# Running the second attention and the second mixture as one program per engine, with the attention's last batch finished between the mixture's first quarter units

## The edit

The two blocks become one. The attention's function now returns one function per engine and one per step of the finish. In the mixture's block each engine first runs its part of the attention, without the last batch's finish. The steps of that finish are then called inside the mixture's program: ScalarE's copies before the first weight conversion, the reciprocal before the low weights, the quotient between the second and the third power on GpSimd, the exponential, elu, transposes and addition at quarters 5, 6, 7 and 8. The loads of the mixture's weights are issued at the start of the attention. For this the weights and the small buffers lie behind the attention's in SBUF, while the mixture's large buffers share room with the attention's. Waits on the attention's additions stand ahead of the uses of x and of the PSUM banks.

```diff
@@ -803,15 +803,17 @@
     def __init__(self, k, scr):
         self.scr = scr
         a = Arena(k)
-        self.pm = a.take([8, N])
         self.ctx, self.den, self.r_rows, self.low, self.lone32 = [a.take([N]) for _ in range(5)]
         self.r_in, self.r_out = a.take([HS]), a.take([HS])
         self.tens = a.take([P], BF16)
+        self.finish_end = a.at
+        self.pm = a.take([8, N])
         self.begin = a.at
         self.rows = a.take([2, H, N])
         self.v = a.take([2, N])
         self.fb = a.take([2, N])
         self.small = a.take([2, C * H + D])
+        self.end = a.at
         self.edge = k.masks[:, :, :]
         self.edge_loaded = k.sem("h_edge_loaded")
         self.loaded = [k.sem(f"h_loaded{u}") for u in range(2)]
@@ attention1 @@
-    with nc.Block() as block:
-        @block.sync
-        def _(sp):
-            sp.sem_inc(den_stored, 16)
...
-            def last():
-                reciprocals(B - 1, U_LAST)
-                sp.wait_ge(pv_done, C * B + 2)
-                experts_next.load(sp)
-
-            Peeled.run(sp, body, last)
...
+    def sync(sp):
+        sp.sem_inc(den_stored, 16)
+        experts_next.load(sp)
+
...
+        Peeled.run(sp, body, lambda: reciprocals(B - 1, U_LAST))
+
+    def gpsimd(pool):
+        nc.gpsimd.tensor_copy(lone32, k.lone[:])
+        nc.gpsimd.memset(tens, float(C)).then_inc(tens_ready, 1)
+        pool.wait_ge(tens_ready, 1)
+
+        def body(b, u, _):
+            if not is_first(b):
+                quotient(pool, b - 1)
+
+        Peeled.run(pool, body, lambda: None)
+
+    def quotient(pool, b):
+        pool.wait_ge(copied, 2 * b + 2)
+        pool.wait_ge(rec_loaded, 64 * b + 64)
+        nc.gpsimd.tensor_tensor(ctx[:], ctx[:], r_rows[:], ALU.mult).then_inc(quot_done, 1)
+
...
+    def tensor(pe):
...
+        Peeled.run(pe, body, lambda: None)
+
+    def turn(pe, b, u):
+        pe.wait_ge(elu_done, b + 2)
+        for i in range(C):
+            last = nc.tensor.transpose(k.bank2(4 * u)[:, i * P:(i + 1) * P], ctx[:, i * P:(i + 1) * P], k.ident[:])
+        last.then_inc(turned, 1)
+
+    def vector(dve):
+        dve.sem_inc(added, 2)
+        dve.sem_inc(elu_done, 1)
...
+        Peeled.run(dve, body, lambda: None)
+
+    def reciprocal(dve, b):
+        dve.wait_ge(den_loaded, 16 * b + 16)
+        nc.vector.reciprocal(r_out[:], r_in[:]).then_inc(recip_done, 1)
+
+    def elu(dve, b):
+        dve.wait_ge(exp_done, b + 1)
+        nc.vector.scalar_tensor_tensor(out=ctx[:], in0=low[:], scalar=-1.0, in1=ctx[:],
+                                       op0=ALU.add, op1=ALU.max).then_inc(elu_done, 1)
+
+    def add(dve, b, u):
+        dve.wait_ge(turned, b + 2)
+        x = k.x[:, bass.ds(b * C, C), :].rearrange("p c f -> p (c f)")
+        nc.vector.tensor_tensor(x, k.bank2(4 * u), x, ALU.add).then_inc(added, 1)
+
+    def scalar(act):
+        with act.Fori(0, B // 2 - 1) as pair:
+            for u in range(2):
+                copies(act, 2 * pair + u, u)
+                exponential(act, 2 * pair + u)
+        copies(act, B - 2, 0)
+        exponential(act, B - 2)
+
+    def copies(act, b, u):
+        act.wait_ge(pv_done, C * b + C + 2)
+        act.wait_ge(den_stored, 16 * b + 16)
+        nc.scalar.copy(den[:], k.bank2(4 * u + 2)).then_inc(copied, 1)
+        act.wait_ge(turned, b + 1)
+        nc.scalar.copy(ctx[:], k.bank2(4 * u)).then_inc(copied, 1)
+
+    def exponential(act, b):
+        act.wait_ge(quot_done, b + 1)
+        act.wait_ge(elu_done, b + 1)
+        nc.scalar.activation(low[:], ctx[:], ACT.Relu, scale=-1.0).then_inc(low_done, 1)
+        act.wait_ge(low_done, b + 1)
+        nc.scalar.activation(low[:], low[:], ACT.Exp, scale=-1.0).then_inc(exp_done, 1)
+
+    return {
+        "sync": sync, "gpsimd": gpsimd, "tensor": tensor, "vector": vector, "scalar": scalar,
+        "quotient": lambda pool: quotient(pool, B - 1), "turn": lambda pe: turn(pe, B - 1, U_LAST),
+        "reciprocal": lambda dve: reciprocal(dve, B - 1), "elu": lambda dve: elu(dve, B - 1),
+        "add": lambda dve: add(dve, B - 1, U_LAST), "copies": lambda act: copies(act, B - 1, U_LAST),
+        "exponential": lambda act: exponential(act, B - 1),
+        "added": lambda eng, b: eng.wait_ge(added, b + 3), "valued": lambda eng: eng.wait_ge(pv_done, C * B + 2)}
...
@@ -1734,9 +1735,11 @@
 
     HIDDEN = 512
 
-    def __init__(self, k):
+    def __init__(self, k, attention):
         t = k.t
+        self.attention = attention
         self.arena = a = Arena(k)
+        a.at = attention.end
         self.K = self.HIDDEN // P
         self.w1 = a.take([self.HIDDEN])
@@ -1760,7 +1763,7 @@
             sp.dma_start(dst, src).then_inc(self.loaded, 16)
 
 
-def experts1(k, ex, scr, out):
+def experts1(k, ex, scr, out, before):
 
     nc = k.nc
     a = ex.arena
@@ -1773,14 +1776,12 @@
     SEG_UNITS, SEG_BATCHES = SEG_TILES // T, SEG_TILES // G
 
     w1 = a.take([2, HIDDEN], F16)
+    wg = a.take([2, K, E], F16)
     stats = a.take([G, 6])
     tmp = a.take([3, G])
     mean, ve, rs, offset = a.take([2, G]), a.take([2, G]), a.take([2, G]), a.take([2, G])
-    xn = a.take([XN, G, D])
     xT = a.take([2, 2, T * P], F16)
-    wg = a.take([2, K, E], F16)
     h32 = a.take([2, T * P])
-    h = a.take([2, 2, K, T * P], F16)
     l = a.take([2, G, E])
     expl = a.take([2 * G, E])
     at = a.take([G, E])
@@ -1798,12 +1799,18 @@
     below = a.take([E, E])
     passed = a.take([SORTED, E])
     owner = a.take([SORTED])
+    a.at = 0
+    back = a.take([SEG_TILES, D])
     xb = a.take([2 * XGROUP, D])
+    yb = a.take([2 * XGROUP, D])
+    hb = a.take([2, HIDDEN])
+    assert a.at <= ex.attention.finish_end
+    a.at = ex.attention.finish_end
+    xn = a.take([XN, G, D])
+    h = a.take([2, 2, K, T * P], F16)
     wb = a.take([SLOTS, HIDDEN + D])
     xbT = a.take([3, 2, P], F16)
-    hb = a.take([2, HIDDEN])
-    yb = a.take([2 * XGROUP, D])
-    back = a.take([SEG_TILES, D])
+    assert a.at <= ex.attention.end
 
     at_ = [0]
 
@@ -1848,6 +1855,7 @@
     TILES = SEGS * SORTED
     QUARTERS = FIRST + 4 * SEG_UNITS * SEGS + 7
     XGROUPS = -(-SORTED // XGROUP)
+    EXP_AT, ELU_AT, TURN_AT, ADD_AT = 5, 6, 7, 8
     ADDS = ((FIRST + 34, 1), (FIRST + 52, 2), (FIRST + 62, 2))
     DONE_AT = {}
 
@@ -1887,6 +1895,8 @@
     with nc.Block() as block:
         @block.sync
         def _(sp):
+            before["sync"](sp)
+            before["added"](sp, B - 1)
             for s in range(SEGS):
                 sp.wait_ge(table_step, TABLE_STEPS * (s + 1))
@@ -1912,6 +1922,8 @@
 
         @block.gpsimd
         def _(pool):
+            before["gpsimd"](pool)
+
             def power(g):
                 pool.wait_ge(ln_step, LN_STEPS * (g + 1))
@@ -1937,7 +1949,10 @@
                         out=back[:, i_t % SEG_TILES, :], out_offset=None, in_=scr.sorted_y,
                         in_offset=bass.IndirectOffsetOnAxis(ap=place_i[:, i_t:i_t + 1], axis=0)).then_inc(gathered[b % 2], 16)
 
-            for g in range(4):
+            for g in range(2):
+                power(g)
+            before["quotient"](pool)
+            for g in range(2, 4):
                 power(g)
             for s in range(SEGS):
@@ -1954,6 +1969,8 @@
 
         @block.tensor
         def _(pe):
+            before["tensor"](pe)
+            before["added"](pe, B - 2)
             pe.wait_ge(ex.loaded, 16 * len(ex.loads))
             nc.tensor.matmul(k.ps[:, H_BANKS[0], :], ones, ex.w1, start=True, stop=True).then_inc(cols_summed, 1)
@@ -2044,6 +2061,10 @@
                         hidden_tile(n)
                     if 1 <= n <= TILES:
                         output_tile(n - 1)
+                if quarter == TURN_AT:
+                    before["turn"](pe)
+                if quarter == FIRST - 1:
+                    before["added"](pe, B - 1)
                 if m < UNITS:
                     hidden(m, j)
@@ -2055,6 +2076,8 @@
 
         @block.scalar
         def _(act):
+            before["scalar"](act)
+            before["copies"](act)
             act.wait_ge(w_step, 2)
             nc.scalar.activation(w1[:, 0, :], ex.w1, ACT.Identity, scale=WS).then_inc(w_high, 1)
@@ -2137,6 +2160,8 @@
                     x_high(m + 1)
                 if j == 3 and m % SEG_UNITS == 0 and 1 <= m // SEG_UNITS <= SEGS:
                     exponentials(m // SEG_UNITS - 1)
+                if quarter == EXP_AT:
+                    before["exponential"](act)
                 if quarter in DONE_AT:
                     deliver(DONE_AT[quarter])
@@ -2144,6 +2169,8 @@
         def _(dve):
             tt, stt, ts = nc.vector.tensor_tensor, nc.vector.scalar_tensor_tensor, nc.vector.tensor_scalar
             red = nc.vector.tensor_reduce
+
+            before["vector"](dve)
 
             def fold_bias():
@@ -2161,6 +2188,8 @@
 
             def statistics(g, part):
                 base = LN_STEPS * g
+                if part == 0:
+                    before["added"](dve, g)
```

(101 more changed lines are left out.)

## The program it belongs to

```python
def _L1_gnn_ref(x, adj, W, a):
    ...
    Wh = jnp.einsum('bnf,hfd->bhnd', x, W)
    ...
    e = ei[:, :, :, None] + ej[:, :, None, :]
    e = jnp.where(e > 0, e, ALPHA * e)
    e = jnp.where(adj[None, None] > 0, e, MASK_VAL)
    att = jax.nn.softmax(e, axis=-1)
    h = jnp.einsum('bhij,bhjd->bhid', att, Wh)
    h = h.transpose(0, 2, 1, 3).reshape(B, N, H * hs)
    return jax.nn.elu(h)

def _L1_ffn_ref(x, W1, b1, Wg, bg, Wd, bd):
    ...
    H = jax.nn.gelu(xf @ W1 + b1, approximate=False)
    probs = jax.nn.softmax((H @ Wg + bg) / TEMP, axis=-1)
    assign = jnp.argmax(probs, axis=-1)
    out = jnp.zeros_like(xf)
    for e in range(Wd.shape[0]):
        y = H @ Wd[e] + bd[e]
        sel = (assign == e)[:, None]
        out = out + jnp.where(sel, probs[:, e:e + 1] * y, 0.0)
    return out.reshape(orig_shape)
...
x = x + _L1_gnn_ref(_layernorm(x, axis=-1), adj, L1_gnn_W, L1_gnn_a)
x = x + _L1_ffn_ref(_layernorm(x, axis=-1), L1_ffn_W1, L1_ffn_b1, L1_ffn_Wg, L1_ffn_bg, L1_ffn_Wd, L1_ffn_bd)
```

## The kernel as it stood

| | before |
|---|---|
| median of three runs | 1875.68 us |
| profiled execution, its own time | 1884.61 us |
| its span | 1882.8 us |
| TensorE busy | 1528.4 us (81%) |
| VectorE busy | 1337.9 us (71%) |
| ScalarE busy | 818.1 us (43%) |
| GpSimd busy | 463.3 us (25%) |
| TensorE, VectorE, ScalarE busy in 1437 to 1464 us (attention) | 20.21, 25.74, 1.93 us of 27 |
| the same in 1500 to 1530 us | 6.52, 9.89, 7.69 us of 30 |
| the same in 1560 to 1600 us (mixture) | 28.95, 26.75, 28.64 us of 40 |

### Profiler output for the unedited kernel

How to read it: one execution, slowest core, us unless ns; L and a number is a source line. 1 busy time by engine, 2 the same in 40 slices (tenths; PEclk the granted TensorE clock), 3 DMA queues, 4 the chain that set the end, 5 groups by cost and what they waited for, 6 DMA issues and landing times. The chain is left out here.

```text
span 1882.8 us, 37286 instructions
## 1 busy us (share of the span) xinstructions
PE 1528.4 (81%) x14130; PEld 804.8 (43%) x14202; DVE 1337.9 (71%) x2672; ACT 818.1 (43%) x1275; POOL 463.3 (25%) x469
## 2 busy tenths in 40 slices
PE   5769999999999399999999566788777547899882
PEld 3522222222222156666666451222222124688882
DVE  6636777777777678888887578999998556544432
ACT  2466666666666154444444260001000057565441
POOL 2340000000000125555555410200002114306434
PEclk9889999999999799999999778989999867899996
DMA  8543433333333550000000171222320120446684
GB/s 279 223 160 85 118 108 109 108 108 108 108 108 75 182 201 2 1 2 2 1 2 2 74 268 42 82 81 96 114 101 13 32 65 31 155 156 193 224 281 137
DMA packets 130165, 199.36 MB, mean 106 GB/s; under 512 B 35824, under 2 KB 83760, under 8 KB 128464
## 3 DMA queue, kind: packets, MB, share of 16 engines
q1 hardware_dynamic: 106928, 179.02, 28.9%
q10 hardware_dynamic: 18976, 9.70, 1.8%
q0 software_dynamic: 4096, 8.40, 1.5%
HBM read 109.50 MB, written 57.41 MB: 89 GB/s over the span
## 5 line engine op out<-in xcount | busy, mean ns | idle before, releaser
L655 ACT ACTIVATE arena<-ps 128x1024 f32<-128x1024 f32 x256 | 248.2, 1022 | 189.8 <-PE ps L582 189.8
L1242 DVE SCALAR_TENSOR_TENSOR arena<-arena,masks 128x1024 f32<-128x1024 f32 x256 | 316.6, 1307 | 8.8 <-PEq L1194 5.3
L1211 PE MATMUL ps<-arena 128*32 128x512 f32 x2048 | 247.4, 629 | 72.6 <-DVE arena L1242 72.6
L674 DVE TENSOR_SCALAR arena<-arena 128x1024 f32<-128x1024 f32 x256 | 170.1, 676 | 91.8 <-ACT arena L655 90.3
L1496 ACT ACTIVATE arena<-ps 128x512 f16<-128x512 f32 x256 | 152.1, 595 | 172.1 <-PE ps L1426 170.4
L1462 PEld LDWEIGHTS ps<-arena 128*128 128x128 f16 x3072 | 191.1, 98 | 60.1 <-DVE arena L1601 5.0
L1426 PE MATMUL ps<-arena 128*128 128x512 f16 x768 | 208.4, 382 | 6.4 <-DVE arena L1601 6.2
L1462 PE MATMUL ps<-arena 128*128 128x128 f16 x3072 | 210.9, 219 | 1.4 <-DVE arena L1601 0.7
L1601 DVE SCALAR_TENSOR_TENSOR arena<-ps,arena 128x512 f16<-128x512 f32 x256 | 172.4, 685 | 55.4 <-ACT arena L1496 54.6
L1714 POOL TENSOR_TENSOR arena<-arena 128x512 f32<-128x512 f32 (+2 forms) x192 | 157.1, 818 | 158.9 <-DVE arena L1660 148.2
L1211 PEld LDWEIGHTS ps<-arena 128*32 128x32 f32 x2048 | 62.9, 115 | 250.7 <-issue 130.2
(11 more groups left out here) (227 smaller groups left out, 2251.7 us busy)
## 6 DMA issues: line engine op xcount, KB each, us to landing
arena<-rec_rows SPq DMA_DIRECT2D x256, 128.0 KB, 2.7
arena<-arena SPq DMA_DIRECT2D x92, 320.0 KB, 3.0
arena<-gat_rows SPq DMA_DIRECT2D x8, 2048.0 KB, 7.4
qk_parts<-arena SPq DMA_DIRECT2D x8, 1024.0 KB, 4.4
arena<-qk_parts SPq DMA_DIRECT2D x32, 256.0 KB, 2.8
gat_values<-arena SPq DMA_DIRECT2D x16, 512.0 KB, 2.9
arena<-gat_values SPq DMA_DIRECT2D x16, 512.0 KB, 8.5
sorted_x<-arena SPq DMA_DIRECT2D x12, 512.0 KB
```

Source lines behind the costliest of these rows:

```text
L655: nc.scalar.activation(weights(c, n), k.bank2(BANKS[2 * (n % 2)]), ACT.Exp, scale=SCALE).then_inc(exp_done, 1)
L674: nc.vector.tensor_scalar(p, p, E_LO, E_HI, ALU.max, ALU.min).then_inc(clip_done, 1)
L1211: last = nc.tensor.matmul(k.ps[h * HS:(h + 1) * HS, 4 * u + bank + half, :], w[:, u, c * P + h * HS:c * P + (h + 1) * HS], halves(pm[:, 4 ...
L1242: nc.vector.scalar_tensor_tensor(out=pm[:, 4 * (c % 2) + h, :], in0=rows[:, u, h, :], scalar=small[:, u, c * H + h:c * H + h + 1], in1=edg ...
```

## On the chip

New time over old: 0.9942, so faster.

The changed kernel took 1862.54 us, the median of six runs, against 1874.18 us for the kernel before in the runs beside it: a ratio of 0.9942 with a 95% interval of 0.9915 to 0.9969, or about 11 us less. Timed again on another chip it took 1853.39 us (12 runs) against 1868.5 us (23 runs), a ratio of 0.9934 (0.9910 to 0.9958). Its profiled execution took 1860.28 us.

A forecast was written before the change was run, and what follows sets the result against it. The prediction took the kernel, where the change acts, as bound by a hand-over between two stages: 23.9 us gained less 8.2 given back leaves 15.7, so 1875.68 - 15.7 = 1860 us, range 1852 to 1868.

The forecast's parts named there:

- The hand-over: Last value matmul to first hidden matmul: 33.3 us before; first hidden matmul forecast at 1504.75, 23.9 us earlier.
- The give-back: Between the quarter units: ScalarE's activations and table loads 4.7 us, VectorE's passes and transposes about 2, late quotient; together 8.2.
- The step on the quotient: GpSimd's quotient, starting near 1508, takes up to 10.68 us beside busy VectorE, ending some 1.5 us after ScalarE wants it.
- the case for a slower kernel: Late quotient stalls ScalarE 10.68 us, TensorE loses its 0.85 clock for the mixture's rest: about 1885 us; slower chance 0.03.
- The early loads: Mixture's weights loaded during the attention: the early load was said to meet little other traffic.

## Review

### Why the prediction held in its sum and missed in some of its steps

The prediction was 1860 us (1852 to 1868) and the time was 1862.54. The forecast gain was 15.7 us; by the medians it was 11.6 us (1874.18 - 1862.54), and 15.1 when both kernels were timed again on another chip (1868.5 - 1853.39). A gain of over 0.5% had been given a chance of 0.89: the measured 0.58% is just over it, and its interval goes down to 0.31%. The kernel became faster because the hand-over from the attention to the mixture shrank from 33.3 us to 7.8 in the traces, and 10.2 of these 25.5 us were given back in the mixture. The sum, 15.3 us, is within what the ratio of 0.9942 (0.9915 to 0.9969) allows, 5.8 to 15.9 us, at its upper end.

- **Both parts are needed, and the prediction treated them as one.** The wait had two branches of nearly the same length: the mixture's weights, which landed 24.5 us after the last value matmul, and the last batch's finish, whose addition ended 19.9 us after it and was followed by the norm and its hand-over to TensorE, 9.2 us (1505.44 - 1496.27) in the trace with the finish put first. With the finish put ahead of the mixture and the weights early, the gap from the last value matmul to the first hidden one stayed 28.7 us and the kernel's ratio to the one before was 0.9970 and 0.9979 in two timings. With the finish between the quarters and the weights late, the gap stayed 32.8 us and the ratio was 1.0069, slower. Only with both did it fall to 7.8, and timed side by side, twelve runs each, the whole change was 10.2 us faster by the medians than with the finish put first.
- **The hand-over, forecast 23.9 us, measured 25.5.** The prediction took 8.80 us from the column sums to the first hidden matmul out of the old trace and 0.6 us for the reciprocal. Measured were 7.85 us in all (1494.09 - 1486.24). The column sums took 1.13 us instead of 2.08: TensorE came straight from the value matmuls and was granted 1.00 for them (2.4 GHz), where before, after a wait for the weights, it was granted 0.50 (1.2 GHz); and the reciprocal lay where VectorE waited anyway.
- **The give-back, forecast 8.2 us, was mis-sized: 11.0 over the first three units, 10.2 to the end.** Its steps were forecast at 6.7 us: 4.7 for ScalarE's two passes and two table loads, about 2 for VectorE's two passes and the transposes. With exponential, elu, transposes and addition left out, three units took 28.4 us instead of 35.4, so these steps cost 7.1 of the 9.1 us for which they keep the engines busy. The passes and loads on ScalarE were right: 1.05 + 1.28 + 1.06 + 1.28 us in the trace. With a Relu in place of the exponential the loads went, and three units took 32.7 instead of 35.4 us, so here both loads came on the path in full. The Trainium skill, "ScalarE: Activation LUTs", section "What ACT_TABLE_LOAD costs", gives about 1283 ns for a load and a drain of about 1380 ns with it; the load agrees with the 1.28 us here, while two switches cost 2.7 us in all, so no such drain shows in this stretch.
- **The step on the quotient failed.** It was forecast at up to 10.68 us and 1.5 us late for ScalarE. It took 2.35 us and was done 6.1 us before ScalarE asked for it. Instead it held up VectorE: a subtraction with both inputs in SBUF, started 0.6 us after the quotient, took 2.31 us instead of 0.67 and ended 0.55 us after it. The Trainium skill, "SBUF — State Buffer", section "Who interferes with whom", says that such an instruction of VectorE contends with a GpSimd instruction that reads SBUF, that the port pair they share is an exclusive lock, and that the order of issue decides who blocks; the trace agrees.
- **The clock was missing from the sum.** It stood only in the case for a slower kernel, as a loss for the whole rest of the mixture. The first three units were granted 0.64, against 0.85 before. With exponential, elu, transposes and addition left out they took 28.4 us at 0.68, 4.0 us more than before, of which the subtraction explains 2.0. The other 2 us go with the lower clock: the small matmuls that rank the rows by expert, ahead of the fourth unit, took 3.44 us there and 3.43 in the changed kernel, both at 0.50, and 1.97 at 0.92 before, which is 1.5 of the 2 us. What lowered the clock stays open. It was not a shorter rest of TensorE alone, since with the weights late TensorE idled 24.00 us first and the units were granted 0.69; nor the four steps alone, since without them it was 0.68. All the kernels with the low clock have the quotient beside the held-up subtraction, and TensorE's next hidden matmuls then came after 4.09 us of idle time in the changed kernel, 4.52 with the weights late, and 2.54 before; no run took the quotient alone away.
- **The early loads did no harm, as forecast.** The attention's first VectorE instruction started at 1140.04 us before and 1140.02 after, with 22 loads issued beside it, and its first batch's sums were copied at 1182.74 and 1182.72.
- **The mis-sized terms partly cancel, which is luck.** 25.5 - 10.2 = 15.3 stands beside the forecast 23.9 - 8.2 = 15.7. The sum was nearer than its steps, and nearer than the traces can tell: from the first hidden matmul to the end the changed kernel took 364.4 us in one trace and 358.2 in another.

### What to carry to other kernels

When two stages meet, list every branch that the first instruction of the next one waits for, with its length. Here two branches of 24.5 and 19.9 us lay side by side, and shortening one alone brought a third to a half of the gain, or a loss. Work moved into a stage whose engines alternate on the path costs most of its length there, table switches included (here 7.1 of 9.1 us), and what comes with it, a held-up neighbour and a lower granted clock, cost 4 us more. So only moves that free much more than they bring are worth it: here 25.5 for 10.2 us.

### What the runs showed of the hardware

The quotient on GpSimd (128x1024, both inputs in SBUF) runs in one of two ways, and the same batch of the attention goes either way in different runs. One batch of the kernel before, from the timeline:

```profile
1245.28 16.45 DVE L1242 SCALAR_TENSOR_TENSOR arena<-arena,masks 128x1024 f32<-128x1024 f32 x12
...
1250.89 2.59 POOL L1184 TENSOR_TENSOR arena<-arena 128x1024 f32<-128x1024 f32 x1 [35.91 <-DMA arena<-gat_rec]
```

And the same twelve instructions in another batch, whose quotient started at 1423.17 and took 10.68 us, with what VectorE waited for after it:

```profile
1417.29 14.33 DVE L1242 SCALAR_TENSOR_TENSOR arena<-arena,masks 128x1024 f32<-128x1024 f32 x12
...
1436.06 1.22 DVE L1252 SCALAR_TENSOR_TENSOR arena<-arena 128x1024 f32<-128x1024 f32 x1 [4.44 <-ACT arena L1290]
```

Either the quotient takes 2.59 us and VectorE's twelve instructions take 16.45, or it takes 10.68 and they take 14.33, and then VectorE idles 4.44 us because the elu comes late. Over all traces the short way takes 2.3 to 3.5 us. The second way goes with a longer attention. The profile of the kernel before had three such quotients (10.72, 10.68 and 9.17 us) and its value matmuls took 349.8 us from first to last; the trace with the finish left out had two and took 344.2; the other six traces, the change's own two among them, had one (8.9 to 9.4 us, always in the last but one batch's finish) and took 340.8 to 340.9. So a second long quotient goes with 3.4 us more and a third with 5.6 more. Together this is the 9.05 us by which the profiled pair differs ahead of the hand-over. That the change makes long quotients rarer is not shown: one profile of the kernel before is too little to tell.
